# Edge groups of one 128-row tile in place of two, and 17 expert tiles a bank in place of 18

**Trace summary.** How to read it: one execution, slowest core, us unless ns; L and a number is a source line. 1 busy time by engine, 2 the same in 40 slices (tenths; PEclk the granted TensorE clock), 3 DMA queues, 4 the chain that set the end, 5 groups by cost and what they waited for, 6 DMA issues and landing times. The chain is left out here.

```text
span 1961.1 us, 33358 instructions
## 1 busy us (share of the span) xinstructions
PE 1662.8 (85%) x10199; PEld 1196.7 (61%) x10200; DVE 975.0 (50%) x1983; ACT 726.2 (37%) x1707; POOL 558.7 (28%) x655
## 2 busy tenths in 40 slices
PE   0991076899999796998999999579999999898994
PEld 0540033788888454557999999455555555655663
DVE  9220199667676386450000000558888888442233
ACT  1220043555555233543112221155555555432231
POOL 4777500110110121250000000335555554132132
PEclk9996599999999898898999999769999999998997
DMA  6200280110100600657656650455555555628985
GB/s 175 59 7 6 76 332 0 33 22 12 21 11 1 139 18 1 230 144 267 237 189 227 233 195 9 139 166 156 155 158 154 154 153 153 205 62 275 329 274 173
DMA packets 134769, 262.35 MB, mean 134 GB/s; under 512 B 35904, under 2 KB 53668, under 8 KB 130204
## 3 DMA queue, kind: packets, MB, share of 16 engines
q1 hardware_dynamic: 93564, 175.62, 27.6%
q0 software_dynamic: 41120, 85.63, 15.3%
HBM read 203.73 MB, written 57.38 MB: 133 GB/s over the span
## 5 line engine op out<-in xcount | busy, mean ns | idle before, releaser
L1916 PE MATMUL acc<-prod,ohy 128*64 128x256 f32 x1176 | 276.6, 385 | 6.1 <-DVE prod L2029 6.0
L1961 ACT ACTIVATE ohy<-oh,RECS 128x64 f32<-128x64 f32 x784 | 208.2, 336 | 166.8 <-PE acc L1916 166.8
L1916 PEld LDWEIGHTS acc<-prod,ohy 128*64 128x64 f32 x1176 | 153.8, 137 | 145.9 <-issue 81.1
L1893 POOL DMA_INDIRECT rows<-up_dram,idx x196 | 185.6, 947 | 172.0 <-DVE prod L2029 147.2
L1919 PE MATMUL acc<-prod,ohy 128*64 128x256 f32 x784 | 200.8, 395 | 0.0
L2029 DVE TENSOR_TENSOR prod<-w_ps,rows 128x768 f32<-128x768 f32 x196 | 185.4, 946 | 0.0
L246 POOL DMA_INDIRECT rec_dram<-recs,pos x157 | 154.3, 983 | 69.8 <-issue 48.9
L1692 DVE TENSOR_SCALAR FT<-y_ps,b2T 128x188 f32<-128x188 f32 x32 | 13.2, 413 | 321.3 <-PE y_ps L1641 321.3
L620 PE MATMUL ps<-ohS,ohD 128*128 128x512 f16 (+1 forms) x392 | 71.6, 311 | 117.8 <-DVE ohS L601 116.3
L1629 PE MATMUL hid_ps<-FT,W 128*128 128x188 f32 x1024 | 167.1, 325 | 0.7 <-ACT FT L1666 0.7
L1629 PEld LDWEIGHTS hid_ps<-FT,W 128*128 128x128 f32 x1024 | 164.7, 192 | 0.9 <-issue 0.9
(11 more groups left out here) (375 smaller groups left out, 2621.8 us busy)
## 6 DMA issues: line engine op xcount, KB each, us to landing
W<-in_L_ffn_w SPq DMA_DIRECT2D x16, 4096.0 KB, 16.4
bankW_sp<-in_L_ffn_W_sp SPq DMA_DIRECT2D x2, 4096.0 KB, 25.6
xin<-zeros SPq DMA_DIRECT2D x31, 256.0 KB
h_dram<-h3e SPq DMA_DIRECT2D x24, 256.0 KB, 4.5
h<-h_dram SPq DMA_DIRECT2D x24, 256.0 KB, 2.7
QF<-q_dram SPq DMA_DIRECT2D x20, 250.0 KB, 4.2
xin_sp<-zeros SPq DMA_DIRECT2D x18, 256.0 KB
xin_fq<-zeros SPq DMA_DIRECT2D x18, 256.0 KB
```

What stands on the lines that cost most here:

```text
L1893: pool.indirect_dma_start(out=rows[:, t, :], out_offset=None, in_=up_dram, in_offset=bass.IndirectOffsetOnAxis(ap=idx[:, par, t:t + 1], ax ...
L1916: upper = lambda m: nc.tensor.matmul(acc[0:HALFB, bank, :].rearrange("p (b c) -> p b c", c=MUL)[:, m:4:3 - m, :], ohs[:, 1 + m, :], pr[:, ...
L1961: last = nc.scalar.activation(ohy[:, t % OHY, i, :], oh[:, par, t, :], ACT.Copy, scale=RECS[:, bass.ds(BATCH * g + t, 1), 4 + i])
```

**Old kernel.**

| | before |
|---|---|
| time, median of 3 (us) | 1960.01 (1959.44 to 1961.6) |
| the profiled execution: its own time, its span (us) | 1962.72, 1961.1 |
| TensorE matmul busy over the span | 1662.8 us, 85% |
| VectorE busy | 975.0 us, 50% |
| ScalarE busy | 726.2 us, 37% |
| GpSimd busy | 558.7 us, 28% |
| 0 to 150 us: sorting, queries, keys, values: TensorE, VectorE busy | 104.87, 67.56 us |
| 150 to 375 us: counting edges in its second half: TensorE, VectorE | 101.77, 119.41 us |
| 1230 to 1680 us: row sending and messages: TensorE, VectorE | 415.56, 356.82 us |
| 1770 to 1961 us: last experts: TensorE, VectorE | 154.91, 55.03 us |

**Reference program.**

```python
# layer 1: attention over edges (the softmax runs over the edges of a receiver, so repeats count)
e = jnp.einsum('ehd,ehd->eh', k[src], q[dst]) / np.sqrt(DK)
ex = jnp.exp(e - jax.ops.segment_max(e, dst, num_segments=n)[dst])
attn = ex / jax.ops.segment_sum(ex, dst, num_segments=n)[dst]
a = jax.ops.segment_sum(attn[:, :, None] * v[src], dst, num_segments=n)
...
# layer 3: messages; h is 64 wide, tpw 4 * 128
for W in (W_mlp1, W_mlp2, W_mlp3):
    h = SILU_2MOM * silu(h @ W / sqrt(W.shape[0]))
w1, w2, w3, w4 = jnp.split(h @ W_mlp4 / sqrt(64), 4, axis=-1)
s0, s1 = x0[sender], x1[sender]
p1 = w1 * s0 * y0
p2 = (w2 * s0)[:, :, None] * y1[:, None, :]
p3 = w3[:, :, None] * s1 * y0[:, None, :]
p4 = w4 * jnp.einsum('eum,em->eu', s1, y1) / SQRT3
msg0 = segment_sum(concatenate([p1, p4]), receiver)
msg1 = segment_sum(concatenate([p2, p3]), receiver)
...
# layer 4: for each of two banks of 8 experts, every node goes to its best expert
expert = jnp.argmax(probs, axis=-1)
h = gelu(buf[expert] @ W1[expert] + b1[expert], approximate=False)     # 512 -> 256
y = (h @ W2[expert] + b2[expert]) * gate                               # 256 -> 512
```

**Change tried.**

`EPP` becomes 1, so a group is one tile of 128: 176 groups and 176 tiles. What the kernel does once a group is then done once a tile: the grant on GpSimd, one `ohD` instruction and the waits on VectorE, the `take_sums` addition and its register load. One register of regions still serves four groups, which are now four tiles. The rounding of `TT1` to an even number goes: 17 tiles a bank, 34 in all. The rest adapts to the new counts: loops whose tail is a whole batch, a wider row of numbers for the group starts, index tiles that live only through the attention, and store waits that count what was issued.

```diff
--- before.py
+++ after.py
@@ -21,7 +21,7 @@
 HEADS, DK = 8, 64
 
 
-LANES, EPP = 128, 2
+LANES, EPP = 128, 1
 HALFB, BLOCKS, REGIONS, REGION, CRING = 64, 2 * TILES, 4, 1024, 8
 EMAIN = EDGES // LANES
 ETAIL = EDGES - EMAIN * LANES
@@ -52,7 +52,6 @@
 
 FF1 = 256
 TT1 = (NODES + EXPERTS * (LANES - 1)) // LANES
-TT1 += TT1 % 2
 ROWS1 = TT1 * LANES
 BANKS = ("sp", "fq")
 SILU_2MOM = 1.679177
@@ -129,14 +128,13 @@
         zeros = sb("zeros", [128, DIM])
         count = sb("count", [128, 128])
         tiny = sb("tiny", [128, 1])
-        blockI, turnI = (sb(n, [128, GROUPS + 1], I32) for n in ("blockI", "turnI"))
-        quadI = sb("quadI", [128, QUADS], I32)
-        endI, low = sb("endI", [128, BLOCKS], I32), sb("low", [128, GROUPS])
-
-
-
-
-        def front(KT, V):
+        blockI = sb("blockI", [128, GROUPS + 1], I32)
+        low = sb("low", [128, GROUPS])
+
+
+
+
+        def front(KT, V, turnI, quadI, endI):
 
             with ExitStack() as st:
                 sb, pb = tile_in(st), bank_in(st)
@@ -162,6 +160,7 @@
                 tmp = sb("tmp", [LANES, BLOCKS, ECOLS])
                 rows, base, grp = sb("rows", [LANES, BLOCKS]), sb("base", [LANES, BLOCKS]), sb("grp", [LANES, BLOCKS])
                 gI, start = sb("gI", [LANES, BLOCKS], I32), sb("start", [LANES, BLOCKS])
+                numbers = sb("numbers", [LANES, GROUPS])
                 odd, even = sb("odd", [LANES, GROUPS]), sb("even", [LANES, GROUPS])
                 region4 = sb("region4", [LANES, 4 * QUADS], I32)
                 fill = sb("fill", [LANES, ETILES // FILLS, REC])
@@ -222,6 +221,8 @@
                         nc.gpsimd.memset(earlier[:], 0.0)
                         nc.gpsimd.memset(ones[:], 1.0)
                         nc.gpsimd.memset(tiny[:], EPS)
+                        nc.gpsimd.iota(numbers[:], pattern=[[1, GROUPS]], base=0, channel_multiplier=0,
+                                       allow_small_or_imprecise_dtypes=True)
                         nc.gpsimd.iota(count[:], pattern=[[1, 128]], base=0, channel_multiplier=0,
                                        allow_small_or_imprecise_dtypes=True)
                         nc.gpsimd.memset(zeros[:], 0.0).then_inc(consts, 1)
@@ -312,7 +313,7 @@
                                                     ALU.subtract, ALU.mult).then_inc(applied, 1)
 
 
-                        every = count[:, 0:GROUPS]
+                        every = numbers[:]
                         for sums, first in ((odd, 1), (even, 2)):
                             step(nc.vector.tensor_scalar(sums[:], every, start[:, first:first + 1], None, ALU.is_ge))
                             for b in range(first + 2, BLOCKS, 2):
@@ -522,7 +523,7 @@
 
             return QS, tiles_scored, q_split, stage, split
 
-        def count_edges(LA, stage, split):
+        def count_edges(LA, stage, split, turnI, quadI, endI):
 
             HALFN = NODES // 2
             PARTS = [(0, 512), (512, HALFN - 512)]
@@ -609,13 +610,13 @@
                         pe.wait_ge(cleared, 1)
                         pe.sem_inc(counted, CRING)
 
-                        def sums(g, k, regions):
+                        def sums(g, k, slot0, regions):
                             region = ((regions >> (2 * k)) & (REGIONS - 1)) * REGION
 
                             pe.wait_ge(hot, g + 1)
                             pe.sem_inc(tick, 1)
                             for t in range(EPP):
-                                slot = EPP * k + t
+                                slot = EPP * slot0 + t
                                 for c0, cn in PARTS:
                                     last = nc.tensor.matmul(ps[:, bass.ds(region + c0, cn)], ohD[:, slot, :],
                                                             ohS[:, slot, c0:c0 + cn], start=False, stop=False, skip_group_check=True)
@@ -624,14 +625,15 @@
                         def regions_of(quad):
                             return pe.value_load(quadI[0:1, bass.ds(quad, 1)], min_val=0, max_val=REGIONS ** 4 - 1)
 
-                        with pe.Fori(0, GROUPS // 4) as r:
-                            regions = regions_of(r)
-                            for k in range(4):
-                                sums(4 * r + k, k, regions)
-                        if GROUPS % 4:
-                            regions = regions_of(GROUPS // 4)
-                            for k in range(GROUPS % 4):
-                                sums(GROUPS // 4 * 4 + k, k, regions)
+                        with pe.Fori(0, GROUPS // AHEAD) as r:
+                            for quad in range(AHEAD // 4):
+                                regions = regions_of(AHEAD // 4 * r + quad)
+                                for k in range(4):
+                                    sums(AHEAD * r + 4 * quad + k, k, 4 * quad + k, regions)
+                        for g in range(GROUPS // AHEAD * AHEAD, GROUPS):
+                            if g % 4 == 0:
+                                regions = regions_of(g // 4)
+                            sums(g, g % 4, g % AHEAD, regions)
 
                     @block.scalar
                     def _(act):
@@ -1823,6 +1825,8 @@
         def messages(MSG, picks):
             BATCH = 8
             FULL, REST = ETILES // BATCH, ETILES % BATCH
+            SIZES = [BATCH] * FULL + [REST] * (REST > 0)
+            LOOPS = (len(SIZES) - 1) // 2
             OHY = 4
             with ExitStack() as st:
                 sb, pb = tile_in(st), bank_in(st)
@@ -1848,13 +1852,16 @@
                 load_mix, first_added, store_rows, fetch_rows, rows_stored, mix_on_pe, mix_on_act, mix_on_dve = send_rows(st, picks)
 
                 def rounds(engine, body):
-                    with engine.Fori(0, FULL // 2) as r:
+                    with engine.Fori(0, LOOPS) as r:
                         for par in range(2):
                             body(2 * r + par, par, BATCH)
-                    for g in range(FULL // 2 * 2, FULL):
-                        body(g, g % 2, BATCH)
-                    if REST:
-                        body(FULL, FULL % 2, REST)
+                    for g in range(2 * LOOPS, len(SIZES)):
+                        body(g, g % 2, SIZES[g])
+
+                def next_size(g):
+                    if not isinstance(g, int):
+                        return BATCH
+                    return SIZES[g + 1] if g + 1 < len(SIZES) else 0
 
                 with nc.Block() as block:
                     @block.sync
@@ -1938,7 +1945,7 @@
                                     pair = t // 2 + 1
                                     if pair < tiles // 2:
                                         weigh(g, par, pair)
-                                    elif tiles == BATCH:
+                                    elif next_size(g):
                                         weigh(g + 1, 1 - par, 0)
                                 pe.wait_ge(products, n + 1 + BATCH)
                                 pe.wait_ge(weighted, n + 1 + BATCH)
@@ -2030,15 +2037,12 @@
                                                         w[:, 2:4, :].unsqueeze(2).to_broadcast([128, 2, 3, MUL]),
                                                         s[:, 1:4, :].unsqueeze(1).to_broadcast([128, 2, 3, MUL]), ALU.mult
                                                         ).then_inc(products, 1)
-                                if t == 0 and tiles == BATCH:
+                                if t == 0 and next_size(g):
 
                                     dve.wait_ge(weighted, BATCH * g + BATCH)
-                                    if isinstance(g, int) and g + 1 == FULL:
-                                        mark(g + 1, 1 - par, REST)
-                                    else:
-                                        mark(g + 1, 1 - par, BATCH)
-                                if t % 2 == 1:
-                                    take_sums(BATCH // EPP * g + t // 2, (t // 2 + 1) % 2)
+                                    mark(g + 1, 1 - par, next_size(g))
+                                if t % EPP == EPP - 1:
+                                    take_sums(BATCH // EPP * g + t // EPP, (t // EPP + 1) % 2)
 
                         rounds(dve, work)
                         take_sums(GROUPS, (GROUPS - 1) % 2)
@@ -2490,7 +2494,7 @@
                             rows = slice((n % TT1) * LANES, (n % TT1 + 1) * LANES)
                             if n == TT1:
                                 for u in range(STORES):
-                                    pool.wait_ge(stored[u], 16 * (TT1 // STORES))
+                                    pool.wait_ge(stored[u], 16 * len(range(u, TT1, STORES)))
                             pool.wait_ge(y_moved, n + 1)
                             pool.dma_start(yout1[BANKS[n // TT1]][rows, :], ye[n % STORES]).then_inc(stored[n % STORES], 16)
                             t = n - TT1
@@ -2499,7 +2503,7 @@
                                     pool.wait_ge(added, t - 1)
```

(8 more changed lines are left out.)

**Forecast.** It took TensorE to set the messages' pace before, and TensorE and VectorE to wait for each other in turn after. The terms -13 + 11 - 9 - 3 + 2 = -12 us gave 1948 us, range 1925 to 1975 us.

**Effect.** The edit cost 2.3% of the run time.

The changed kernel takes 2008.14 us (median of 8 runs, 2002.51 to 2014.1); the kernel before, timed beside it, took 1962.65 us (8 runs). The ratio is 1.0234, 95% interval 1.0215 to 1.0252: it is slower by about 45 us. The profiled execution has a span of 2005.2 us, 44.1 us more than before.

The account below looks back on a forecast made before the run.

Parts of the forecast that it names:

- the counting of edges: Counting stage: 176 tiles at 0.6 us each on VectorE, 106 us against some 95 us before, a cost of about 11 us.
- the bound of the counting by TensorE: Counting stage: TensorE's pause of 1.04 us returns every four tiles, 44 times 1.41 + 1.04 us, 108 us.
- The strongest way named for the other side: GpSimd's grant once a tile, 0.8 us each: counting 141 us instead of 106, time 1983 us; chance of slower overall 0.25.
- VectorE's time for a tile's one-hots: Counting stage: narrow one-hot perhaps 0.25 us, half of 0.67 us and a little for the loop, 0.6 us a tile.
- The messages: Message stage: 88 pairs of tiles at 4.1 us, 361 us against 374 us for 98 pairs, a gain of 13 us.
- The last experts: Last expert stage: two tiles fewer of 36, at 4.3 us of TensorE a tile, save about 9 us.
- the edge network and its neighbours: Edge network: it loses a tenth of its tiles, a gain of perhaps 3 us.
- the front: Ahead of the stages: wider index work costs about 2 us.

**Why the prediction was wrong.**

The main cause, outright: the counting of edges went from 102 to 168 us, 66 us more where the prediction had put 11, because TensorE's own instruction stream costs a fixed 0.70 us a *group* there (the tiles under one grant of a region: two before, one now), plus about 1.7 us for two register loads and a branch in eight groups, and the change made 176 groups out of 98. The rest of the kernel gained 22 us.

**The step that failed** is the bound of the counting by TensorE. The prediction took the 2.82 us in which TensorE counted four groups of two tiles, halved it to 1.41 us for four groups of one tile, and got 44 x (1.41 + 1.04) = 108 us. It took the time for that of the products. Measured, four groups of one tile took 2.83 us, with half the products. The traces also record the instructions of TensorE's sequencer beside the products. In the middle of four groups one group is, in both kernels and without the weight loads,

```
before: ALU_OP, wait, ALU_OP, ALU_OP, FUSED_REGOPS, MATMUL, FUSED_REGOPS, MATMUL, MATMUL, MATMUL
after:  ALU_OP, wait, ALU_OP, ALU_OP, FUSED_REGOPS, MATMUL, FUSED_REGOPS, MATMUL
```

With two more products of zero weights in each tile, at the same addresses, the kernel took 2005.6 us, against 2008.1 us: doubling the products cost nothing. With a second register load put into the middle of each four groups of the kernel before, that kernel rose from 1962.8 to 1979.1 us: a load cost its full 0.66 us. With the regions fixed when the kernel is built, so that TensorE loads no register and works out no address (and the counts land in the wrong place), its stretch of counting, from the first product to the last, fell from 166 to 142 us. And with GpSimd's grant cut to one in four tiles in both, the same edit took that stretch from 166 to 91 us. The kernel before had the same bound: four products took 0.56 us at a clock of 1.00 in the kernel with doubled products, and in the kernel before a group took 0.70 us at 1.00; the row that the prediction halved showed the stream.

A tile was shorter where these instructions lay ahead of its products. With TensorE kept busy by 24 products ahead of the counting, those of the first four tiles were done by 246.2 us and the first product of the counting started at 247.46 us: the first seven tiles came at 0.36 us each on average, all later ones at 0.69 us or more.

**The strongest way named for the other side** was GpSimd's grant (its leave to count a tile into a region), once a tile, at 0.8 us each, 141 us for the counting and 1983 us in all, above the range that the prediction gave. No row stood behind the 0.8 us. Its size was right and its place was not: in its loop the grant came once in 0.75 us, more slowly in the first 45 us. But with one grant for four tiles the kernel took 2007.5 us, no gain, since TensorE is slower still; with TensorE's address work gone the counting took 142 us, with VectorE waiting for GpSimd at each turn of its loop; and with the grants cut as well it took 91 us. The grants are the second cost, right under the first. Removing either one alone would have left most of the loss.

**VectorE's time for a tile's one-hots**, put at 0.6 us, was a little high: it takes 0.50 us where nothing holds it. It is not what bounds the stage.

**The clock was an effect, not the cause.** In the changed kernel TensorE's clock is granted at 0.50 through the whole counting; before it was 0.96 on average from the first product to the last, and a first theory, formed from the trace after, blamed it. The theory is wrong: in the kernel with doubled products the clock was 1.00 from 255 us on and the counting took 167.5 us against 167.9. At half clock the two products of a tile take 0.51 us, still less than the 0.70 us of the stream. Nor did the stream itself follow the clock: its steps are 0.10 us, and 0.15 us behind the wait, at 0.50 in the changed kernel and at 1.00 in the one with doubled products.

**The other terms held in their sum, in part by luck.** The messages were put at 4.1 us for a pair of tiles and -13 us; they took 4.16 us a pair, from 3.80 and not 3.82, and gave only 5.7 us, since each 0.1 us of a pair is 9 us. There the reason was right: the addition into the sums, 0.69 us, stands once a tile between two products of VectorE, and TensorE waits for VectorE in turn: from 1375 to 1700 us its products waited 40 times for VectorE's, 20.5 us together, and its weight loads 22.0 us for the additions, where the stage before had one such wait, of 6.0 us. The last experts gave 10.3 us where 9 were expected, the edge network and its neighbours 3.5 for 3, the front was 1.4 us shorter instead of 2 longer, and 1.2 us that the prediction did not name came from the output mix, the gates and the shared network. Together they were put at -23 us and are -22: the 7 us that the messages fell short were made up by the others, and of these the edge network and the front had no row behind their terms.

**What to carry to other kernels.**

Before a loop's work unit is made smaller, list for each engine what is done once a unit (register loads, address arithmetic, semaphore steps), also on engines whose busy time looks like payload: here a group took TensorE 0.70 us with two products in it and with four, and it was a run with other payload and the same stream that told which of the two set the time. Two engines carried such a cost at nearly the same height, TensorE with 0.92 us a tile and GpSimd with 0.75; taking away the grants alone gave nothing, with TensorE's address work gone it gave 52 us. A lower granted clock beside a slower stage was no proof: at 1.00 in place of 0.50 the counting took 167.5 us in place of 167.9. Raise the engine's activity without changing its stream and see if the time moves.

**What the runs showed of the hardware.**

- A register load on TensorE, with the arithmetic that follows, made a pause of 0.64 to 0.68 us in the changed kernel from 300 to 400 us, 1.05 to 1.08 us with the loop's branch (1.23 to 1.24 us in the kernel with 24 products ahead); two together with the branch 1.82 to 1.83 us as a rule.
- One step of register arithmetic on TensorE's sequencer started 0.10 us after the other in the median, before and after the change, at a clock of 1.00 and of 0.50.
- The two products of a tile (512 and 113 columns, 16 bit) took TensorE 0.51 us at a clock of 0.50 and 0.28 us at 1.00; with a region looked up for each tile a tile within four took 0.70 us at either (0.69 to 0.74 us).
- GpSimd's grant (register load, wait, increment) came once in 0.75 us in its loop in the changed kernel from about 282 us on, though the profile shows no busy time for it.
- Register loads were slower in the stretch with DMA traffic. In the changed kernel the load alone took TensorE 0.59 to 1.14 us until 280 us, where the DMA busy share was 1.04 to 1.05, and 0.30 us from 300 to 400 us, with no DMA traffic; a grant of GpSimd took 1.0 to 1.5 us in most of the first stretch. That the traffic is the reason wasn't tried.
